# Output projection in four parts of 32 columns, and a fifth half group on VectorE

### What does this kernel compute?

```python
Q, K, V = X @ Wq + bq, X @ Wk + bk, X @ Wv + bv          # split into 16 heads of 16
attn = softmax(einsum('bhqd,bhkd->bhqk', q, k) / sqrt(16))
out = einsum('bhqk,bhkd->bhqd', attn, v)
out = out.transpose(0, 3, 2, 1).reshape(b, s, 256)
x = layernorm(X + out @ Wo + bo)
h = silu(x @ w_gate * s_gate) * (x @ w_up * s_up)         # int8 weights, inner width 1024
x = layernorm(x + h @ w_down * s_down)
```

### What was edited?

In the twelve calls of `project_out` for chunks 0 to 2, each matmul of 128 stationary columns becomes four matmuls of 32 columns, which write 32 partitions each of the same PSUM bank. The calls of the last chunk keep their form. `poly_tiles` gives five key tiles in place of four in steps 6, 10 and 14.

```diff
         def poly_tiles(s):
 
-            return [] if s == 0 else [10, 13] if s == 1 else [2, 5, 8, 11, 14] if s in (2, 3, 4) else [2, 6, 10, 13]
+            return [] if s == 0 else [10, 13] if s == 1 else [2, 5, 8, 11, 14] if s in (2, 3, 4) or s % QUADS == 2 else [2, 6, 10, 13]
...
                 half = j % 2
+                dst = ps[:, out_bank(c, j // 2), half * HID:(half + 1) * HID]
                 for ko in range(KO):
-                    last = nc.tensor.matmul(ps[:, out_bank(c, j // 2), half * HID:(half + 1) * HID],
-                                            at32[:, ko, CH * j:CH * (j + 1), :].rearrange("p d u -> p (d u)"),
-                                            wo[:, ko, :], start=(ko == 0), stop=(ko == KO - 1))
+
+
+                    if c < LAST:
+                        for d in range(CH):
+                            last = nc.tensor.matmul(dst[UW * d:UW * (d + 1), :], at32[:, ko, CH * j + d, :],
+                                                    wo[:, ko, :], start=(ko == 0), stop=(ko == KO - 1))
+                    else:
+                        last = nc.tensor.matmul(dst, at32[:, ko, CH * j:CH * (j + 1), :].rearrange("p d u -> p (d u)"),
+                                                wo[:, ko, :], start=(ko == 0), stop=(ko == KO - 1))
                 if half:
                     last.then_inc(wo_psum, 1)
```

### Where does the old version spend its time?

One profiled execution on the slowest core, in us unless ns is written; L12 is line 12 of the kernel. 1 busy time (PEld: TensorE's weight loads), 2 busy tenths in 40 slices (PEclk: granted clock), 3 DMA queues, 4 the chain that ended last, 5 costly groups with the idle time before them and its releaser, 6 DMA issues.

```text
span 601.8 us, 10478 instructions
## 1 busy us (share of the span) xinstructions
PE 589.7 (98%) x3952; PEld 249.9 (42%) x3952; DVE 419.7 (70%) x772; ACT 508.9 (85%) x614; POOL 54.4 (9%) x51
## 2 busy tenths in 40 slices
PE   8999999999999999999999999999999999999994
PEld 7883222222222232222232232222323227988974
DVE  6671006889898767697676668888767696686875
ACT  4549999999999999999999999999999995163351
POOL 7606000000000000000000000003000001102021
PEclk9999999999999999999999999999999999999998
DMA  9567884211112010101211010112010000101102
GB/s 212 88 105 89 120 114 89 35 22 24 31 36 42 8 33 5 33 13 29 58 19 28 11 28 11 29 32 46 7 32 7 8 4 9 39 2 35 36 1 70
DMA packets 36184, 24.70 MB, mean 41 GB/s; under 512 B 24930, under 2 KB 30946, under 8 KB 35538
## 3 DMA queue, kind: packets, MB, share of 16 engines
q1 hardware_dynamic: 34932, 23.42, 22.9%
q10 hardware_dynamic: 1200, 0.59, 0.4%
HBM read 6.56 MB, written 4.33 MB: 18 GB/s over the span
## 4 chain that ended last, share of the span: by engine, by line
PE 84%; SPq 8%; DVE 2%; DMA 2%; ACT 1%; issue 1%; ACTq 0%; POOLq 0%; POOL 0%; DVEq 0%
PE ps L1238 38%; PE ps L1210 26%; PE ps L1347 10%; PE ps L1324 4%; SPq L389 4%; PE ps L1080 3%; PE ps L1260 3%; SPq L391 2%; SPq L399 1%; DMA k_stack<-k_part 1%; DMA x_tok<-in_L_attn_X 1%; DVE attn_q L800 1%; PE ps L1278 1%; SPq L378 1%; PE ps L1066 1%
## 5 line engine op out<-in xcount | busy, mean ns | idle before, releaser
L641 ACT ACTIVATE probs<-ps 128x1024 f32<-128x1024 f32 (+1 forms) x512 | 446.4, 1109 | 15.3 <-PE ps L1210 14.8
L1238 PE MATMUL ps<-probs,v_all 128*17 128x512 f32 x1926 | 269.1, 598 | 1.2 <-DVE attn_q L800 0.5
L1210 PE MATMUL ps<-q_slot,k_stack 51*128 51x512 f32 x1024 | 200.0, 460 | 0.8 <-DVE bits L868 0.8
L1210 PEld LDWEIGHTS ps<-q_slot,k_stack 51*128 51x128 f32 x1024 | 85.4, 184 | 223.2 <-ACT probs L641 209.6
L868 DVE TENSOR_SCALAR bits<-ps 128x512 int32<-128x512 f32 x61 | 42.0, 689 | 52.7 <-PE ps L1210 35.5
L660 ACT ACTIVATE sg<-ps,sgate_c 128x512 f32<-128x512 f32 x32 | 22.1, 689 | 49.5 <-PE ps L1347 49.5
L1238 PE MATMUL ps<-poly,v_all 128*17 128x512 f32 x122 | 63.1, 599 | 0.0
L800 DVE COPY attn_q<-ps 128x512 f32<-128x512 f32 x16 | 11.1, 692 | 69.9 <-PE ps L1238 69.9
L1238 PEld LDWEIGHTS ps<-probs,v_all 128*17 128x17 f32 x1926 | 33.6, 95 | 62.2 <-issue 51.5
L892 DVE SCALAR_TENSOR_TENSOR poly<-poly,bits 128x512 f32<-128x512 f32 x61 | 43.7, 717 | 6.3
L888 DVE SCALAR_TENSOR_TENSOR poly<-poly,mant 128x512 f32<-128x512 f32 x61 | 42.2, 692 | 2.1
(11 more groups left out here) (99 smaller groups left out, 451.6 us busy)
## 6 DMA issues: line engine op xcount, KB each, us to landing
q_slot<-qy SPq DMA_DIRECT2D x64, 64.0 KB
k_stack<-k_part SPq DMA_DIRECT2D x12, 256.0 KB
at_dram<-attn_q SPq DMA_DIRECT2D x64, 34.0 KB
at<-at_dram SPq DMA_DIRECT2D x8, 272.0 KB, 2.9
q_slot<-qy SPq DMA_DIRECT2D x64, 32.0 KB
x_tok<-in_L_attn_X SPq DMA_DIRECT2D x14, 128.0 KB, 5.7
k_stack<-k_part SPq DMA_DIRECT2D x12, 128.0 KB
out<-out_tmp SPq DMA_DIRECT2D x12, 128.0 KB, 2.2
```

Source lines behind the costliest of these rows:

```text
L641: nc.scalar.activation(probs[:, slot_of(g), first:2, :].rearrange("p a b -> p (a b)"), ps[:, 2 * ring + first:2 * ring + 2, :].rearrange(" ...
L1210: last = nc.tensor.matmul(ps[:, 2 * ring + half, :], k_stack[s % QUADS][base:base + ROWS, p, kt * P:(kt + 1) * P], q_slot[slot][base:base ...
L1238: last = nc.tensor.matmul(ps[32 * hh:32 * hh + VW, ACC, :], v_all[:, tiles[hh], NQ * (s % QUADS) + hh, :], prob, start=(kt == 0), stop=(kt ...
```

### What were the times without the change?

| | |
|---|---|
| time, median of 3 runs | 604.43 us (603.85 to 604.56) |
| profiled execution: time, span | 603.95 us, 601.8 us |
| TensorE matmul busy | 589.7 us (98%) |
| ScalarE busy | 508.9 us (85%) |
| VectorE busy | 419.7 us (70%) |
| scores, L1210 | 200.0 us busy |
| value products, L1238 | 269.1 + 63.1 us busy |
| exponentials on ScalarE, L641 | 446.4 us busy, 15.3 idle before them |
| first and last value product start | 48.4 and 497.5 us |

### What did the forecast say?

The prediction took TensorE to bound the steps with projections. From 604.4 us it took 1.4 us for twelve projections and 0.3 us for the fifth half group, giving 602.7 us, range 600.8 to 604.8.

### Did it help?

The kernel needs nearly the same time, 0.46% less.

| | before | after |
|---|---|---|
| time, median | 604.43 us (603.43 to 604.56, 5 runs) | 601.28 us (601.02 to 601.94, 5 runs) |
| ratio, 95% interval | | 0.9954 (0.9939 to 0.9968) |
| profiled execution: time, span | 603.95, 601.8 us | 601.94, 600.2 us |
| end of step 1 to end of step 14 (start of the L800 copies) | 106.31 to 472.05: 365.74 us | 107.26 to 470.63: 363.37 us |
| ScalarE idle on scores, 188 to 498 us | 4.9 us | 3.9 us |

The kernel is 0.46% faster; the interval stands for 1.9 to 3.7 us. Inside the attention loop the traces differ by 2.37 us. The span of the profiled execution is only 1.6 us shorter, because it had lost 0.95 us before the first projection (the copy that ends step 1 starts at 107.26 in place of 106.31) and gained 0.2 us behind step 14.

The account below looks back on a forecast made before the run.

Parts of the forecast that it names:

- What bounds the steps with projections: Steps carrying the output projection: TensorE bounds them, 16 x 1.64 + 2 x 1.06 = 28.36 us of 28.80 measured.
- ScalarE's stalls behind projections: Steps with projections: ScalarE idles 0.43 to 0.45 us only behind a projection.
- How the projection gets shorter: Projections inside the loop: streaming stays; the first weight load shrinks, 190 to 95 ns, and may hide behind the value products.
- The size of that term: Twelve projections inside the loop: each saves 0.05 to 0.2 us, 0.12 likeliest, 1.4 us in all.
- The fifth half group: Steps 6, 10, 14: half an activation leaves ScalarE, seven VectorE operations come; saves 3 x 0.1 = 0.3 us.
- The way to a slower kernel: Twelve projections: sixteen unhidden loads each, 1.52 us for 1.06, add 5.5 us, about 610 us; slower by over 0.2%: 0.11.

### Why was the prediction right: the projection's time on TensorE, with one term too small and one that came to nothing?

The kernel gained 3.15 us by its medians (604.43 to 601.28 us, interval 1.9 to 3.7), and the forecast was 602.7 us in a range of 600.8 to 604.8. The main cause is that each of the twelve projections inside the attention loop costs TensorE 0.2 us less, because its first weight load (190 ns) is no longer waited for: from the value products ahead of it to the scores behind it 1.85 us in place of 2.05. With the four parts alone the kernel took 601.65 us against 604.03, and the thirteen steps 2 to 14 took 363.34 us against 365.74, a gain of 2.40 us; 12 x 0.2 = 2.4. With both edits these steps took 363.37.

- **What bounds the steps with projections.** The forecast counted 16 units of 1.64 us and two projections of 1.06, 28.36 us of 28.80, and took TensorE for the bound. Right: the 0.2 us saved at each projection came through in full, 0.40 us in step 5 and 0.40 in step 6. (ScalarE's stalls behind projections, put at 0.43 to 0.45 us, go down to 0.38, at 230.20; nothing rests on it.)
- **How the projection gets shorter.** The forecast said that streaming stays and only the first weight load can go, by being smaller and by hiding behind the value products. Right: four loads now start 0.42 us ahead of the projection's matmuls. With two parts of 64 columns none does, the wait ahead of the projection stays at 0.99 us, and the steps gain 0.58 us in place of 2.4. With the four parts put ahead of the value products, the loads of the value products hide in their turn and 2.27 us of the gain remain. So what counts is that two adjoining groups divide the array in the same way.
- **The size of that term.** This step was off: 0.12 us a projection, 1.4 in all, where 0.2 and 2.4 were measured. The forecast chose a value between a first load that only gets shorter (190 to 95 ns) and one that is hidden whole, and it is hidden whole. The saving shows in two places. Ahead of the projection, four loads run beside the value products, and the distance falls from 0.99 to 0.87 us. Inside it, the first matmul held the second back for 0.32 us at full width, 0.27 with two parts and 0.22 with four, where every later matmul follows at 0.22; so the distance to the scores falls from 1.06 over 1.01 to 0.98. Both together, full width and two parts cost 0.20 and 0.15 us more than four parts, about the length of their first loads of 190 and 137 ns.
- **The fifth half group.** Booked at 0.3 us, measured at none: alone it gave a ratio of 1.0001 (0.9986 to 1.0016) and left steps 2 to 14 at 365.75 us against 365.74. ScalarE did less and waited 1.5 us longer for scores (6.4 against 4.9 us from 188 to 498 us). The step that failed was to take the 0.4 us between 28.36 and 28.80 for slack that ScalarE could fill. About half of it is the border of the step, where the value products wait for VectorE's copy of the results: there one unit takes 1.87 us in place of 1.64, before (216.73 to 218.60) and with the fifth half group alone (216.45 to 218.32). Another unit took 1.77 us before and fell to 1.64 with the fifth half group, but two more grew by 0.05 us each, and step 6 came to 28.78 us in place of 28.80. Beside the four parts it did nothing either (363.37 against 363.34 us).
- **What was luck.** The two terms missed in opposite ways: 1.4 + 0.3 = 1.7 us was forecast for the loop, and 2.4 + 0 measured. The 0.3 us that came to nothing brought the sum nearer to the result.
- **The way to a slower kernel.** The forecast priced sixteen small loads one after another at 5.5 us, with 95 ns for each (at the 110 ns that a load of 32 columns took it would have been 8.4). They don't run one after another: twelve loads of 110 ns took 0.56 us, beside the matmuls.

What stays open is the last part of the median's gain. The traces show 2.37 us in the loop and the medians 3.15; the interval holds both. Fifteen further executions of the kernel before ran from 603.14 to 605.37 us with a median of 604.03, and against that median the changed kernel is 2.75 us faster and the four parts alone 2.38.

### What carries over to other kernels?

When a short full-width matmul sits beside packed ones in a stretch that TensorE bounds, try cutting it into the same column parts as its neighbour: here the streaming stayed as long, and its first weight load moved into the neighbour's shadow. Before moving work off an engine, ask which engine bounds that very step; here ScalarE was busy almost all the time and still not the bound, and its saved time came back as waiting. For gains of half a per cent, compare marks inside the traces (the same copy at the end of each step), since the times of whole executions scatter by as much as the gain.

### What did the runs show of the hardware?

In step 1 the ring of scores stands still until VectorE has read its first scores, and the program makes VectorE wait there until all keys are loaded by DMA. How long that takes differs from run to run with nothing changed ahead of it: VectorE began at 93.65 us with the fifth half group alone, 93.93 before, and 94.88 after. In the run with the projection ahead of the value products TensorE stood idle for 1.39 us there, and then its granted clock fell. The stretches of that run, one microsecond each; the figure behind the five engines (PE, PEld, DVE, ACT, POOL) is the granted clock, then come the DMA share and GB/s:

```profile
94.00:95.00 1.00, 0.01 (x2) 0.00 (x0) 0.44 (x1) 1.00 (x2) 0.00 (x0) 1.00 0.38 103
95.00:96.00 1.00, 0.60 (x6) 0.24 (x8) 0.93 (x3) 0.28 (x1) 0.00 (x0) 0.79 0.94 291
96.00:97.00 1.00, 1.00 (x9) 0.13 (x8) 0.97 (x3) 0.91 (x1) 0.00 (x0) 0.50 0.75 243
97.00:98.00 1.00, 1.00 (x10) 0.18 (x4) 0.96 (x3) 0.11 (x1) 0.00 (x0) 0.50 0.51 92
98.00:99.00 1.00, 1.00 (x8) 0.35 (x11) 0.90 (x2) 0.34 (x1) 0.00 (x0) 0.50 0.53 88
99.00:100.00 1.00, 1.00 (x12) 0.15 (x10) 0.36 (x1) 1.00 (x2) 0.00 (x0) 1.00 0.43 70
```

The clock is at 0.50 (1.2 GHz) for about three microseconds. Eight value products took 1.91 us there in place of 1.05, and ScalarE waited 0.80 and 1.54 us. Step 1 of that run took 31.21 us, against 29.09 before. In the kernel after, the idle time at that place was 1.25 us and the clock stayed at 1.00. That the idle time is what made the clock fall is not shown.

A weight load has a part that doesn't shrink with its columns. For float32 the medians were 95 ns for 17 columns, 110 for 32, 137 for 64 and 190 for 128, about 83 ns and 0.84 ns a column. Loads of different column parts overlap: eight of 17 columns took 0.13 us together.
